# Own and neighbour products as three fp32r products of parts, with the columns turned out ahead of the next root

## What was changed

- The columns of a tile and both weights are split into a high part of type fp32r and a low part. `own_columns` becomes `columns_high` (ScalarE casts from the PSUM bank) and `columns_low` (VectorE subtracts, from the same bank). Each product over four k-blocks becomes twelve fp32r products.
- The raw weights now lie in the memory of gathered rows and count operands (which the normalized tiles 2 to 9 overwrite later), their parts in the memory of the first mixture's weights and results. wcs is loaded behind the last turned expert rows, wns behind the third store of expert 14, both on one semaphore.
- ScalarE casts wns right behind the last copy of `expert_out(15)`, and wcs behind three more pieces of adj, once all expert rows are stored. VectorE makes both low parts ahead of `combine(0)`.
- VectorE's order becomes `combine(t)`, `columns_low(t - 1)`, `norm3(t)`, `add_alpha(t - 2)`; ScalarE's `columns_high(t - 1)`, `root(t)`, `neighbour_out(t - 2)`. TensorE's order stays.
- SP's loads for the last mixture wait for the last own product.
- The first loads of edges share one semaphore; the gathers and VectorE wait for all four.

```diff
         x4p = sb("x4_parts", [P, 2, NF, T1], f32r)
-        sb("behind_x4", [P, H4_AT - X4_AT - 2 * NF * T1])
+        x3p = sb("x3_parts", [P, 2, 2, NF, P], f32r)
+        sb("behind_x3", [P, H4_AT - X4_AT - 2 * NF * T1 - 4 * NF * P])
         h4p = sb("h4_parts", [P, 2, 2, 2, T1], f32r)
         sb("behind_h4", [P, W4_AT - H4_AT - 8 * T1])
         w4b = sb("w4_odd", [P, 2, 2, 1024], f32r)
...
         with nc.sbuf_tensor("mid", [P, MID], f32) as mid:
             pass
         w4a = sb("w4_even", [P, 2, 2, 1024], f32r)
-        sb("behind_even", [P, MID - 4096])
+        wcp = sb("wc_parts", [P, 2, NF, F], f32r)
+        wnp = w4a.rearrange("p a k f -> p (a k f)").rearrange("p (a k f) -> p a k f", a=2, k=NF)
+        sb("behind_parts", [P, MID - 8192])
         w4p = w4a, w4b
 
 
         xh3 = big[:, 5120:10240].rearrange("p (t f) -> p t f", f=F)
-        xT3 = big[:, 10240:11264].rearrange("p (s k n) -> p s k n", s=2, k=NF)
         beta_s = big[:, 15360:20480].rearrange("p (t f) -> p t f", f=F)
         ulo, uhi, reln = basef, dstf, rel
         base3 = sb("base3", [P, NB * NGRP])
         base3i = basei[:, 0:NB * NPITCH]
-        wcs = m(0, 2048).rearrange("p (k f) -> p k f", k=NF)
-        wns = m(2048, 2048).rearrange("p (k f) -> p k f", k=NF)
+        wcs = big[:, 6144:8192].rearrange("p (k f) -> p k f", k=NF)
+        wns = big[:, 8192:10240].rearrange("p (k f) -> p k f", k=NF)
         cnt = sb("cnt", [P, UH])
         rcnt = sb("rcnt", [P, UH])
...
-            sp.wait_ge(S["up"], EX0)
-            sp.dma_start(wcs[:, :, :], wc.rearrange("(k p) f -> p k f", p=P)).then_inc(S["wc_in"], 16)
+            sp.wait_ge(S["xe_tp"], 3 * EX0)
+            sp.dma_start(wcs[:, :, :], wc.rearrange("(k p) f -> p k f", p=P)).then_inc(S["graph_in"], 16)
             for h in range(2):
                 e = EX0 - 2 + h
                 for s in range(3):
                     sp.wait_ge(S["y_out"], 3 * e + s + 1)
                     sp.dma_start(ye_d[e * CAP + s * ST:e * CAP + (s + 1) * ST, :], ysb[:, h, s]).then_inc(S[f"y_st{h}"], 16)
-
-            sp.wait_ge(S["down"], 3 * EX0)
-            sp.dma_start(wns[:, :, :], wn.rearrange("(k p) f -> p k f", p=P)).then_inc(S["wn_in"], 16)
-
-            sp.wait_ge(S["xh3_ready"], NT)
+                if h == 0:
+                    sp.wait_ge(S["n_ready"], 1)
+                    sp.dma_start(wns[:, :, :], wn.rearrange("(k p) f -> p k f", p=P)).then_inc(S["graph_in"], 16)
+
+            sp.wait_ge(S["alpha"], NT)
             for e in range(EX1):
...
-            pool.dma_start(src_i[:, 0:NCH], src_cols[:, 0:NCH]).then_inc(S["src_in"], 16)
-            pool.dma_start(src_i[:, NCH:NCH + 2 * BCH], src_cols[:, 0:2 * BCH]).then_inc(S["src_in"], 16)
+            pool.dma_start(src_i[:, 0:NCH], src_cols[:, 0:NCH]).then_inc(S["edges_in"], 16)
+            pool.dma_start(src_i[:, NCH:NCH + 2 * BCH], src_cols[:, 0:2 * BCH]).then_inc(S["edges_in"], 16)
...
-            pool.wait_ge(S["src_in"], 32)
+            pool.wait_ge(S["edges_in"], 64)
...
                 expert_out(e, e % 2, e + 2 < EX0, 16 * (e // 2))
+                if e + 1 == EX0:
+                    act.wait_ge(S["graph_in"], 32)
+                    nc.scalar.copy(wnp[:, 0], wns).then_inc(S["graph_high"], 1)
 
                 for n in range(TURN[e - EXC], TURN[e - EXC + 1]):
+                    if n == TURN[3] + 3:
+                        for h in range(2):
+                            act.wait_ge(S[f"y_st{h}"], 16 * (EX0 // 2 + 2))
+                        nc.scalar.copy(wcp[:, 0], wcs).then_inc(S["graph_high"], 1)
                     if turned_by_act(n):
                         t, q = n // 3, n % 3
                         w_ = min(4 * P, NP - 4 * P * q)
                         act.wait_ge(S["tr"], n + 1)
                         nc.scalar.copy(adj[0:cols(t), t, 4 * P * q:4 * P * q + w_], ps[TBANK[n % 3]][0:cols(t), 0:w_]).then_inc(S["tr_outa"], 1)
 
-            def own_columns(t):
+            def columns_high(t):
 
                 act.wait_ge(S["tp3"], t + 1)
                 if t >= 2:
                     act.wait_ge(S["alpha"], t - 1)
-                nc.scalar.copy(xT3[:, t % 2, :, 0:rows(t)], ps[t % 2][:].rearrange("p (k n) -> p k n", k=NF)[:, :, 0:rows(t)]).then_inc(S["tp3_out"], 1)
-
+                nc.scalar.copy(x3p[:, t % 2, 0, :, 0:rows(t)], ps[t % 2][:].rearrange("p (k n) -> p k n", k=NF)[:, :, 0:rows(t)]).then_inc(S["tp3_high"], 1)
 
...
             for t in range(NT):
+                if t:
+                    columns_high(t - 1)
                 root(t, t + 1)
                 if t >= 2:
-                    own_columns(t - 2)
-                if t >= 3:
-                    neighbour_out(t - 3)
-            own_columns(NT - 2)
-            neighbour_out(NT - 3)
-            own_columns(NT - 1)
+                    neighbour_out(t - 2)
+            columns_high(NT - 1)
...
-            pe.wait_ge(S["wc_in"], 16)
-            pe.wait_ge(S["wn_in"], 16)
             pe.wait_ge(S["y_out"], 3 * EX0)
+            pairs = ((0, 0), (0, 1), (1, 0))
 
             def neighbour_product(t):
-                pe.wait_ge(S["tp3_out"], t + 1)
+                pe.wait_ge(S["tp3_low"], t + 1)
+                if t == 0:
+                    pe.wait_ge(S["graph_low"], 2)
                 if t >= 2:
                     pe.wait_ge(S["beta_out"], t - 1)
                 for k in range(NF):
-                    ins = MM(ps[6 + t % 2][0:rows(t), :], xT3[:, t % 2, k, 0:rows(t)], wns[:, k, :], start=k == 0, stop=k == NF - 1)
+                    for a, c in pairs:
+                        ins = MM(ps[6 + t % 2][0:rows(t), :], x3p[:, t % 2, a, k, 0:rows(t)], wnp[:, c, k, :], start=k == 0 and a + c == 0, stop=k == NF - 1 and a == 1)
                 ins.then_inc(S["beta"], 1)
 
             def own_product(t):
                 if t >= 2:
                     pe.wait_ge(S["alpha_out"], t - 1)
                 for k in range(NF):
-                    ins = MM(ps[2 + t % 2][0:rows(t), :], xT3[:, t % 2, k, 0:rows(t)], wcs[:, k, :], start=k == 0, stop=k == NF - 1)
+                    for a, c in pairs:
+                        ins = MM(ps[2 + t % 2][0:rows(t), :], x3p[:, t % 2, a, k, 0:rows(t)], wcp[:, c, k, :], start=k == 0 and a + c == 0, stop=k == NF - 1 and a == 1)
                 ins.then_inc(S["alpha"], 1)
 
             for t in range(NT):
                 pe.wait_ge(S["xh3_ready"], t + 1)
                 if t >= 2:
-                    pe.wait_ge(S["tp3_out"], t - 1)
+                    pe.wait_ge(S["tp3_low"], t - 1)
...
-            dve.wait_ge(S["edges_in"], 32)
+            dve.wait_ge(S["edges_in"], 64)
...
+            def low(dst, src, high, done):
+
+                V.tensor_tensor(dst, src, high.bitcast(f32), ALU.subtract).then_inc(done, 1)
+
+            def columns_low(t):
+
+                dve.wait_ge(S["tp3_high"], t + 1)
+                low(x3p[:, t % 2, 1, :, 0:rows(t)], ps[t % 2][:].rearrange("p (k n) -> p k n", k=NF)[:, :, 0:rows(t)], x3p[:, t % 2, 0, :, 0:rows(t)], S["tp3_low"])
+
+            dve.wait_ge(S["graph_high"], 1)
+            low(wnp[:, 1], wns, wnp[:, 0], S["graph_low"])
+            dve.wait_ge(S["graph_high"], 2)
+            low(wcp[:, 1], wcs, wcp[:, 0], S["graph_low"])
             dve.wait_ge(S["x1_in"], 32)
             for t in range(NT):
                 combine(t)
-                if t == 0:
-                    norm3(0)
-                elif t >= 2:
-                    norm3(t - 1)
-                if t >= 3:
-                    add_alpha(t - 3)
-            norm3(NT - 1)
-            for t in range(NT - 3, NT):
+                if t:
+                    columns_low(t - 1)
+                norm3(t)
+                if t >= 2:
+                    add_alpha(t - 2)
+            columns_low(NT - 1)
+            for t in range(NT - 2, NT):
                 add_alpha(t)
...
```

More of the change, by code:

```diff
@@ L280, in build @@
         ps = [ctx.enter_context(nc.psum_tensor(f"ps{i}", [P, 512], f32)) for i in range(8)]
-        names = """src_in edges_in rows_in w_in types_cast types_out
+        names = """edges_in rows_in w_in types_cast types_out
         consts norm_ready normed split_h split_r split_m xs_ready xs_out part_ready wbd_ready onet_ready
@@ L288, in build @@
         xe_tp xe_out w1_in0 w1_in1 w2_in0 w2_in1 up relu down y_out y_st0 y_st1 y2_used
-        n_zero n_key n_c n_mm n_acc n_round n_ready tr tr_outa tr_outv xh3_ready alpha alpha_out beta beta_out wc_in wn_in gbias_in tp3 tp3_out
+        n_zero n_c n_mm n_acc n_round n_ready tr tr_outa tr_outv xh3_ready alpha alpha_out beta beta_out graph_in graph_high graph_low gbias_in tp3 tp3_high tp3_low
         gm g_out x4_ready tp4 tp4_high tp4_out w_high0 w_high1 w_low0 w_low1 h_high h_low up1 gelu down1 y1_used moe_in out_st dve""".split()
@@ L578, in _ @@
             with act.If(extra > 0):
-                act.wait_ge(S["src_in"], 32)
+                act.wait_ge(S["edges_in"], 64)
                 for h in range(2):
@@ L1022, in _ @@
```

(3 more changed lines are left out.)

## The computation

```python
def _L1_gnn_ref(x, wc, wn, bias, edge_index):
    alpha = x @ wc
    beta = x @ wn
    src, dst = (edge_index[0], edge_index[1])
    sums = segment_sum(beta[dst], src, num_segments=x.shape[0])
    counts = segment_sum(ones_like(src), src, num_segments=x.shape[0])
    gamma = sums / counts[:, None]
    return alpha + gamma + bias
```

## Baseline

| | us |
|---|---|
| median of three runs | 1124.15 |
| lowest, highest run | 1117.28, 1125.09 |
| the profiled execution | 1121.22 |
| its span in the profile | 1119.7 |
| TensorE busy | 1000.3 (89%) |
| VectorE busy | 704.1 (63%) |
| ScalarE busy | 208.8 (19%) |
| GpSimd busy | 408.0 (36%) |
| share of TensorE in the chain that ended last | 76% |

### Its profile

One profiled execution on the slowest core, in us unless ns is written; L12 is line 12 of the kernel. 1 busy time (PEld: TensorE's weight loads), 2 busy tenths in 40 slices (PEclk: granted clock), 3 DMA queues, 4 the chain that ended last, 5 costly groups with the idle time before them and its releaser, 6 DMA issues.

```text
span 1119.7 us, 21423 instructions
## 1 busy us (share of the span) xinstructions
PE 1000.3 (89%) x8153; PEld 643.0 (57%) x8153; DVE 704.1 (63%) x1537; ACT 208.8 (19%) x311; POOL 408.0 (36%) x451
## 2 busy tenths in 40 slices
PE   1266999999999999999996699999996999997998
PEld 0266666666666666666644466666553444444887
DVE  7877677777677766776525678887654425103564
ACT  4710001101010101010004133322343111001431
POOL 2356566666666565656400423332105200000000
PEclk9986999999999999999997699999998999998999
DMA  7799788888797887888705455556536220003311
GB/s 214 236 359 391 292 268 280 264 285 286 247 298 254 273 256 267 272 274 257 224 19 178 126 166 171 172 182 196 174 118 177 57 75 1 0 1 109 114 57 38
DMA packets 74095, 213.49 MB, mean 191 GB/s; under 512 B 10889, under 2 KB 23717, under 8 KB 74001
## 3 DMA queue, kind: packets, MB, share of 16 engines
q0 software_dynamic: 31536, 143.41, 39.3%
q1 hardware_dynamic: 39457, 63.66, 17.8%
q10 hardware_dynamic: 3008, 5.13, 1.2%
HBM read 190.27 MB, written 21.89 MB: 189 GB/s over the span
## 4 chain that ended last, share of the span: by engine, by line
PE 76%; DMA 12%; issue 5%; DVE 4%; POOL 2%; ACT 1%; DVEq 0%; ACTq 0%; SPq 0%; POOLq 0%
PE ps L769 21%; DMA mid<-xs_d,src_i 10%; PE ps L749 9%; PE ps L1009 8%; PE ps L912 7%; PE ps L899 7%; PE ps L1035 4%; PE ps L1050 4%; PE ps L978 3%; PE ps L985 3%; PE ps L752 2%; PE ps L751 2%; POOL mid L425 2%; PE ps L880 2%; PE ps L889 1%
## 5 line engine op out<-in xcount | busy, mean ns | idle before, releaser
L425 POOL DMA_INDIRECT mid<-xs_d,src_i x324 | 318.0, 982 | 231.2 <-PE ps L752 133.5
L769 PE MATMUL ps<-big 128*128 128x512 f32 (+1 forms) x640 | 295.6, 606 | 1.7 <-DVE big L1245 1.7
L749 PE MATMUL ps<-cb,mid 128*128 128x112 bf16 x2592 | 221.4, 216 | 33.5 <-DMA mid<-xs_d,src_i 18.4
L1243 DVE TENSOR_TENSOR big<-ps,big 128x224 f32 x324 | 126.7, 391 | 134.2 <-PE ps L752 97.6
L749 PEld LDWEIGHTS ps<-cb,mid 128*128 128x128 bf16 x2592 | 166.6, 98 | 76.8 <-issue 44.9
L751 PE MATMUL ps<-cb,mid 128*128 128x56 bf16 x1296 | 208.4, 193 | 0.0
L752 PE MATMUL ps<-cb,mid 128*128 128x56 bf16 x1296 | 205.9, 190 | 0.0
L769 PEld LDWEIGHTS ps<-big 128*128 128x128 f32 (+1 forms) x640 | 115.3, 190 | 121.9 <-issue 120.0
L1245 DVE TENSOR_TENSOR big<-ps,big 128x224 f32 x324 | 127.0, 392 | 11.1
L752 PEld LDWEIGHTS ps<-cb,mid 128*128 128x128 bf16 x1296 | 130.5, 101 | 0.0
L751 PEld LDWEIGHTS ps<-cb,mid 128*128 128x128 bf16 x1296 | 129.4, 100 | 0.0
(11 more groups left out here) (228 smaller groups left out, 1009.3 us busy)
## 6 DMA issues: line engine op xcount, KB each, us to landing
mid<-in_f_w SPq DMA_DIRECT2D x48, 512.0 KB, 5.0
ye_d<-mid SPq DMA_DIRECT2D x14, 624.0 KB
big<-in_bases SPq DMA_DIRECT2D x8, 1024.0 KB, 15.6
mid<-xs_d,src_i POOLq DMA_INDIRECT x324
big<-et_d SPq DMA_DIRECT2D x12, 216.0 KB, 6.4
mid<-in_x SPq DMA_DIRECT2D x3, 768.0 KB, 10.3
big<-in_x SPq DMA_DIRECT2D x9, 256.0 KB, 6.1
x_d<-big ACTq DMA_DIRECT2D x9, 256.0 KB, 4.2
```

The lines of the kernel that those rows point to most:

```text
L425: pool.indirect_dma_start(xg[:, j].rearrange("p s f -> p (s f)"), None, xs_d, bass.IndirectOffsetOnAxis(rows_of[:, j:j + 1], 0)).then_inc( ...
L749: MM(wide.rearrange("p (c m) -> p c m", c=2), xg[:, j, s, f * P:(f + 1) * P], cb[:, h, 0:2, j].rearrange("p c b w -> p c (b w)"), start=s ...
L769: ins = MM(bank[0:rows(t), :], slot3(t)[:, k * NBASE + base, 0:rows(t)], bases_s[base][:, k, :], start=base + k == 0, stop=base == NBASE - ...
L1243: V.tensor_tensor(a, both[:, 0], a, ALU.add).then_inc(S["half_done"], 1)
```

## Measured

Faster: a run takes 1.2% less time than it did.

| | before, us | after, us |
|---|---|---|
| median (4 runs each) | 1120.72 | 1107.68 |
| lowest, highest run | 1116.02, 1125.09 | 1102.66, 1112.39 |
| the profiled execution | 1121.22 | 1112.39 |
| its span | 1119.7 | 1110.7 |

The ratio is 0.9882, with a 95% interval from 0.984 to 0.9925. In a later series of five rounds it was 0.9872 (0.9847 to 0.9896): 1105.34 us against 1119.44. So the change takes about 13 to 14 us off. The forecast was 14.5 us and 1108.5 us. The profile after is of the slowest of its four runs.

What follows compares the result with a forecast made beforehand. TensorE, busy without a break, bounds the layer's section. Products 13.5 us plus earlier start 1.0 make 14.5 us off: 1106.7 from the profiled 1121.22, 1109.7 from the median 1124.15; 1108.5 taken between, range 1101 to 1116.

Steps and rivals of the forecast that it cites:

- The products: Own and neighbour products on TensorE: 24 fp32r passes per tile at 5.52 us instead of 6.87, saving 13.5 us over ten tiles.
- The estimate of 5.18 us: Time of a tile's 24 passes by the skill's 216 ns each, gain 16.9 us; the prediction went by the rows instead.
- VectorE and ScalarE keep up: Tile loop: VectorE's loop takes 4.81 us, 1.15 us less than TensorE's new turn of 5.96, so cost nothing.
- the first rival: Tile loop: VectorE or ScalarE sets the turn, 6.5 us, gain only 9 us, 1112 to 1115 us; chance 0.12.
- The weights' parts: Step 3, ahead of the first tile: ScalarE's two weight casts take 3.8 us, making the first root 0.83 us later.
- the rival of the slow turns: Adjacency's turns: TensorE's pauses lower the clock, transposes take 0.22 us each, start 3 us later, 1112 us; chance 0.08.
- The new order: Start of the tiles: second normalization no longer behind the third combination, so the first product starts 1.0 us sooner.
- Loads: Weight loads: wcs and wns issued sooner, the last layer's weights waiting for the last own product; no time on the chain.
- the merged semaphore: First loads at the kernel's start: one shared semaphore for four loads costs nothing, as VectorE first needs them at 30.77 us.
- fp32r at fp32's price: Products: three fp32r passes cost what fp32 costs, 0.286 us each, the turn stays, 1121 to 1124 us; chance 0.04.
- the clock falling inside the products: Products: passes run at the low clock, half of them giving 1137 us, slower than before; chance 0.06.
- signs: Profile after: first root at 850 to 851 us, first product at 856 to 857, aggregation's first pass near 917.

Runs made afterwards that it cites:

- two passes: Changed kernel without the products of low columns with high weights, two passes per block instead of three: 1092.21 us, section 85.93 us, turn 4.44 us.
- warm kernel: Changed kernel with filler matmuls on TensorE ahead of two of the adjacency's turns and the first two tiles' transposes: 1106.25 us, section 100.36 us.
- the old order: Changed kernel with VectorE and ScalarE in the order from before the change: 1110.35 us, section 104.88 us.
- four passes: Changed kernel with the product of low by low added, four passes per block: 1127.75 us, section 121.24 us, turn 7.73 us.
- the cast twice: Changed kernel with ScalarE's cast of wc made twice in the same place: 1111.19 us, section 104.02 us.
- the low parts behind: Changed kernel with VectorE's two low parts of the weights moved behind the first normalization: 1111.10 us, section 107.51 us.
- the cast in ScalarE's pauses: Changed kernel with wn's cast in two halves in ScalarE's pauses during the last expert's output: median 1104.66 us, ratio 0.9873 to before.
- The order alone: Kernel before with only the new order of VectorE and ScalarE, products still fp32: 1116.34 us, section 114.10 us.

## Review

### Why the prediction came out as it did

The total was right because its large term was. At the start, the delay of the root was put 1.7 us too small; the gain in the products was put 0.7 us too small, which gave part of it back. That the median, 1107.68, lies within 1 us of 1108.5 is partly luck: the forecast started from a median before of 1124.15, and 14.5 us off the 1120.72 of all four runs would have been 1106.2.

1. *The products: right.* 24 passes were forecast at 5.52 us and take 2.75 + 2.72 to 2.77 + 2.72, 5.48 on average. From the first product to the aggregation it is 14.17 us less, against 13.5: 0.4 us of the rest are the ten times 0.04, 0.3 us a first product that loses 0.90 us to the low clock (3.65 against 2.75) where I had left in 1.22. A pass costs 0.228 us in this kernel and 0.226 by the difference between three and four parts. The estimate of 5.18 us was not met, as the rows of the last mixture had said. It rests on 216 ns, which the Trainium skill, "TensorE: Matmul & The Clock Gate", section "Back-to-back issue gap", gives for a matmul by itself; for a stream of pairs of weight load and matmul it has about 131 ns, which the 228 ns here are further from.

2. *VectorE and ScalarE keep up: right.* The windows of the kernel after:

```profile
862.00:870.00 8.00, 8.00 (x35) 6.64 (x34) 4.02 (x9) 2.06 (x4) 2.77 (x3) 0.85 0.44 131
870.00:900.00 30.00, 30.00 (x144) 24.80 (x143) 21.79 (x42) 6.79 (x15) 9.13 (x8) 1.00 0.24 71
```

TensorE is busy 30.00 of 30.00 us. VectorE's wait before `add_alpha`, 3.44 us before, was forecast at 1.2 to 1.4 and is 1.45, just above:

```profile
874.89 0.69 DVE L1595 TENSOR_TENSOR big<-ps,big 128x512 f32<-128x512 f32 x1 [1.45 <-PE ps L994]
```

The spare was 1.15 us by my sum. With two passes the loop itself came to light, 4.44 us, so it is 1.48. My loop had a link that isn't there: `add_alpha` counted from the transposes, which follow the normalization by 0.60 us, with 0.20 more to `add_alpha`. With two passes VectorE starts it 0.46 us behind the normalization, ahead of the transposes, as it only needs the own product of an earlier tile. These 0.34 us are nearly all of the 4.81 - 4.44 = 0.37. It also answers the first rival: its mechanism is real, but 1.5 us away.

3. *The weights' parts: mis-sized, on both engines.* The step said that the first root would be 0.83 us later than before; it is 2.57. The casts themselves are as forecast (1.80 from start to start each, 1.90 assumed). What failed is the sentence that the fourteen copies keep their 6.2 us. Eleven of them, from the second cast to the table load, take 6.9 us in the kernel after (848.34 to 855.25) and 4.88 in the warm one. The windows of the kernel after show why:

```profile
844.00:846.00 2.00, 0.13 (x2) 0.04 (x1) 0.54 (x1) 2.00 (x3) 0.00 (x0) 1.00 0.38 107
846.00:847.00 1.00, 1.00 (x8) 0.87 (x9) 1.00 (x1) 1.00 (x3) 0.27 (x1) 1.00 0.00 0
847.00:848.00 1.00, 0.38 (x4) 0.14 (x2) 0.75 (x1) 1.00 (x1) 1.00 (x1) 0.66 0.07 16
848.00:854.00 6.00, 4.99 (x24) 4.99 (x25) 3.04 (x2) 4.45 (x10) 5.08 (x4) 0.50 0.34 96
854.00:855.00 1.00, 0.56 (x4) 0.31 (x2) 0.82 (x2) 0.79 (x3) 0.69 (x2) 0.92 0.64 221
```

TensorE paused for 1.87 us while ScalarE cast wn, turned three pieces (845.96 to 847.38), and paused again for 1.63 us. The granted clock went from 1.00 to 0.50 at 847.3, as the third of these pieces ended, and stayed there for 6.8 us, in which the 24 transposes of the chain's row at 849.01 take 0.22 us each. This is the rival of the slow turns, to which I had given 0.08 and 3 us. It shows in six of the seven profiles that have both casts in this place and nothing added to TensorE: both of the kernel after, the old order, four passes, the cast twice and the low parts behind. With two passes it did not, and why that one escaped is open, as nothing differs there up to the products; its table load, at 32.48, and its eleven copies, 4.88 us, are those of the warm kernel.

The second pause is not needed for the fall. In the six profiles the clock fell 26.1 to 26.8 us after the last `up`. The first pause lasts from 23.3 to 25.2, and the second begins at 26.6 to 27.0. In three of the six (old order, four passes, cast twice) the clock fell 0.4 to 0.9 us before it began, in the profile shown as it began, and in the other two 0.2 us behind. The warm kernel fills both pauses and the one with the cast in ScalarE's pauses has only one there, of 1.63 us, and the clock stays full through the copies in each of their profiles (one and two). So the fall goes with the first pause, of 1.87 us, in most executions; the prediction's evidence against it, the 4.9 us that the clock had outlasted the work before, was one execution with no such pause ahead. What makes the difference no run here shows. The fall costs 2.0 us (34.48 against 32.48); against the forecast of 32.76 that is 1.7 us late. The rival's 3 us were too high: they priced 36 transposes at the low clock, of which 26 stood behind the second cast.

Under that delay lies another, which the warm kernel laid open. The step had VectorE's subtractions end just before the gathers are in, as if they did not touch each other. They do:

```profile
845.46 2.29 DVE L1604 TENSOR_TENSOR w_even<-big,w_even 128x2048 fp32r<-128x2048 f32 x1 [7.82 <-ACT w_even L652]
848.50 2.29 DVE L1604 TENSOR_TENSOR wc_parts<-big,wc_parts 128x2048 fp32r<-128x2048 f32 x1 [0.76 <-ACT wc_parts L658]
851.10 0.75 DVE L1579 SCALAR_TENSOR_TENSOR big<-big,small 128x512 f32<-128x512 f32 x1 [0.31 <-DMA big<-ye_d,slot_i]
854.15 0.75 DVE L1579 SCALAR_TENSOR_TENSOR big<-big,small 128x512 f32<-128x512 f32 x1 [2.29 <-DMA big<-ye_d,slot_i]
```

Against the two rows of GpSimd above: the first gather's issue ends at 848.58, 0.83 us after the first subtraction (847.75), the second at 851.62, 0.83 us after the second (850.79). The two held issues are 2.67 us longer together than 2 x 0.96. In the kernel after this alone would have set the root at about 35.08 us as in the warm one (its moments are done at 855.84, 35.07 after the last `up`); ScalarE comes 0.7 us later still. So the two faults overlap: with the clock kept up alone the root gains 0.7 us (warm), and with the gathers free alone it gains nothing (35.83 with the low parts behind). Only the kernel with the cast in the pauses, which loosens both, gets 2.3 us.

The Trainium skill says in "SBUF — State Buffer", section "Who interferes with whom", that an operation of VectorE with two inputs in SBUF contends with a GpSimd instruction that reads SBUF, as an exclusive lock. The rows agree for these two: both inputs of the subtraction are in SBUF, the gather reads its slots there, and its issue ends only behind the subtraction. They do not agree in all: the issue at 843.86 in the kernel with the cast in the pauses is not held (0.96 us), and the same section says that `tensor_tensor`, which this subtraction is, was not seen to stall a DMA of GpSimd, where here it does. I had not weighed that section.

4. *The new order: right in its length, its start moved.* From the first root to the first product 6.13 us were forecast, 6.02 measured. The start is 1.7 us late by step 3, so the first product comes 0.63 us later than before instead of 1.0 sooner. The order alone brought it 2.19 sooner, and only 1.27 of these reached the aggregation. With the parts the same order is worth 3.05 us.

5. and 6. *Loads and the merged semaphore: right.* From the aggregation's first pass to the end nothing has changed (185.67 and 185.68 us). That the last `up` came 4.6 us later in the first profile of the kernel after and 2.3 us sooner than before in its second argues against a cost at the front; no run undid the semaphore alone.

The sum as it came out: 14.5 - 1.74 (root) + 0.11 (root to first product) + 0.67 (products) = 13.54 us. The rivals of fp32r at fp32's price and of the clock falling inside the products did not happen: every kernel with three passes has a turn of 5.92 us. The moments that the prediction gave as signs (root at 850 to 851, first product at 856 to 857, aggregation near 917) came out as 856.55, 862.57 and 922.60, of which 4.6 us are the late last `up` of that profile.

### What to carry to other kernels

Take the price of a pass from a place in the same kernel that already runs the same shape and type; multiplied by 240 it carried nearly the whole forecast here. When work is put in front of an engine that feeds TensorE, look at each pause that it makes in TensorE and price what follows at the low clock too. Look in the other engines' rows for what runs at the same time as a new large VectorE operation with two inputs in SBUF, GpSimd's issues of gathers above all, and remember that two delays under one another hide each other. A kernel with the one taken away shows the next.

### What was unexpected of the hardware

- The granted clock fell to 0.50 (26.1 to 26.8 us after the last `up`) after a pause of TensorE of 1.87 us and while or just after it turned three pieces, in six of seven profiles. In the kernel before, it had stayed up for 4.9 us without work.
- A gather's issue on GpSimd takes 0.95 us by itself, 1.85 and 2.74 beside VectorE's subtraction of 128x2048 from SBUF, each of these ending 0.83 us behind it, and up to 1.43 beside the combination. One that started 0.02 us behind such a subtraction took 0.96.
- Starting the first product sooner need not bring the full clock sooner: with the order alone it started 2.19 us sooner and took 0.91 us longer (one execution).
- Filling TensorE's pauses with passes that compute nothing took 2.1 us off the section (100.17 to 98.06, one profile each), though it puts more work on TensorE.
